# Attention and FFN on eight cores: w1 loads behind three transposing DMAs, later 1/std steps, and first q' blocks in halves

### What does this kernel compute?

```python
def _L0_attn_ref(x, W_qkv, W_out):
    y = jnp.einsum('bsh,oh->bso', x, W_qkv).reshape(*x.shape, 3)
    q, k, v = (y[..., 0], y[..., 1], y[..., 2])
    scores = jnp.einsum('bqh,bkh->bqk', q, k) * scale
    attn = jax.nn.softmax(scores, axis=-1)
    ctx = jnp.einsum('bqk,bkh->bqh', attn, v)
    return jnp.einsum('bsh,oh->bso', ctx, W_out)
...
def _L0_ffn_ref(x, router_w, w1, b1, w2, b2):
    router_probs = jax.nn.softmax(jnp.matmul(xt, router_w), axis=-1)
    top_k_probs, top_k_indices = jax.lax.top_k(router_probs, TOP_K)
    ...
    expert_out = jnp.matmul(jax.nn.gelu(jnp.matmul(xt, w1) + b1), w2) + b2
    out = expert_out * jnp.sum(combine, axis=-1, keepdims=True)
...
x = x + _layernorm(_L0_attn_ref(_layernorm(x), L0_attn_W_qkv, L0_attn_W_out))
x = x + _layernorm(_L0_ffn_ref(_layernorm(x), router_w, w1, b1, w2, b2))
```

### What does the change do?

Three things are moved. The eight w1 loads, of which four were issued before the transposing DMAs of the last tiles and four behind the transpose of tile 15's probabilities, now come in parts behind three transposing DMAs: two behind x2T(0), two behind pT(15), four behind uT(14). The normalising units of the `xr` tiles stand at other places of the order: two, not four, among the last q' group's blocks, and six, not four, among the `bm` blocks. In the first q' group the first three blocks are made in two halves of rows, the first half (tiles 0 and 1) before tiles 2 and 3 are transposed.

```diff
-    def keys4(t, c):
+    def keys4(t, c, n=4):
...
             norm_next()
             norm_apply()
-            transpose_x(2)
-            transpose_x(3)
             am_out(i, 1, b, tok)
...
-    def project_q(g, j, toks):
-        b = next_free()
+    def q_part(g, j, b, t0, n):
+
         for i in range(HC):
             aft = []
             if i == 0:
-                aft = [free[b]] + t_xT[4 * g:4 * g + 4]
-            if g == 0 and j % 4 == 0:
+                aft = t_xT[4 * g + t0:4 * g + t0 + n]
+                if t0 == 0:
+                    aft.append(free[b])
+            if g == 0 and t0 == 0 and j % 4 == 0:
                 aft.append(t_am[j // 4][i])
-            tok = MM(bank[b], am[:, i * H + j * 128:i * H + (j + 1) * 128],
-                     keys4(4 * g, i),
+            tok = MM(bank[b][:, t0 * 128:(t0 + n) * 128],
+                     am[:, i * H + j * 128:i * H + (j + 1) * 128],
+                     keys4(4 * g + t0, i, n),
                      i == 0, i == HC - 1, aft, i == HC - 1)
+        return tok
+
+    def q_out(g, j, b, tok, toks):
...
-    norm_at = {0: (0, 1, 2, 4, 6), 1: (0, 3, 6), 3: (1, 3, 5, 7)}
+    norm_at = {0: (4, 5, 6), 1: (0, 3, 6), 3: (4, 7)}
     for g in range(NQG):
         toks = []
-        for j in range(HC):
-            for k in norm_at.get(g, ()):
-                if k == j:
-                    norm_next()
-            if g == 2 and j == 0:
-                norm_apply()
-            project_q(g, j, toks)
-            for k, at_j in enumerate((1, 3, 5, 6) if g == 0
-                                     else (0, 2, 4, 6)):
-                if g < 3 and j == at_j:
-                    transpose_x(4 * (g + 1) + k)
+        if g == 0:
+            three = [next_free() for j in range(3)]
+            q_part(0, 0, three[0], 0, 2)
+            transpose_x(2)
+            transpose_x(3)
+            norm_next()
+            q_part(0, 1, three[1], 0, 2)
+            q_part(0, 2, three[2], 0, 2)
+            for j, b in enumerate(three):
+                q_out(0, j, b, q_part(0, j, b, 2, 2), toks)
+            transpose_after = (2, 4, 5, 6)
+            norm_next()
+            transpose_x(4)
+        else:
+            transpose_after = (0, 2, 4, 6)
+        if g == 2:
+            norm_apply()
+        for j in range(3 if g == 0 else 0, HC):
+            if j in norm_at.get(g, ()):
+                norm_next()
+            b = next_free()
+            q_out(g, j, b, q_part(g, j, b, 0, 4), toks)
+            if g < 3 and j in transpose_after:
+                transpose_x(4 * (g + 1) + transpose_after.index(j))
...
     for n in range(16):
-        if n in (2, 4, 6, 8):
+        if n in (1, 4, 6, 8, 11, 13):
             norm_next()
-        elif n == 9:
+        elif n == 14:
             norm_apply()
         form_b(n)
...
     rescale(e)
-    for n in range(4):
-        load_w1(n, None)
     context(e - 2)
     copy_u(e - 2)
     transpose_u(e - 2)
     transpose_p(e)
-    for n in range(4, 8):
+    for n in range(2):
+        load_w1(n, t_x2T[0])
+    for n in range(2, 4):
         load_w1(n, t_pT[e])
     out_proj(e - 3)
...
     context(e - 1)
     copy_u(e - 1)
     transpose_u(e - 1)
+    for n in range(4, 8):
+        load_w1(n, t_uT[e - 1])
     out_proj(e - 2)
```

More of the change, by code:

```diff
@@ L239, in keys @@
         return xnT[:, t * H:(t + 1) * H].rearrange("p (c k) -> p c k", c=HC)
-    def keys4(t, c):
-        return xnT[:, t * H:(t + 4) * H].rearrange(
-            "p (t c k) -> p c t k", t=4, c=HC)[:, c]
+    def keys4(t, c, n=4):
+        return xnT[:, t * H:(t + n) * H].rearrange(
+            "p (t c k) -> p c t k", t=n, c=HC)[:, c]
     t_ln = [None] * NKT
```

### What does the profiler show before the change?

How to read it: one execution, slowest core, us unless ns; L and a number is a source line. 1 busy time by engine, 2 the same in 40 slices (tenths; PEclk the granted TensorE clock), 3 DMA queues, 4 the chain that set the end, 5 groups by cost and what they waited for, 6 DMA issues and landing times.

```text
span 1107.7 us, 13844 instructions; the slowest of 8 cores (1103.0 to 1107.7 us)
## 1 busy us (share of the span) xinstructions
PE 1066.6 (96%) x5041; PEld 487.0 (44%) x5120; DVE 344.9 (31%) x709; ACT 314.4 (28%) x512; POOL 96.9 (9%) x171
## 2 busy tenths in 40 slices
PE   5899899999999999999997899999999999999996
PEld 2454344444444444444443344444444444444443
DVE  0653732334333333334333113123003300330033
ACT  0564322233322232233322113302330133013300
POOL 7320000000000000000010112001000000000000
PEclk9999899999999999999999899999999999999999
DMA  9999955432343444433339899943201220120011
GB/s 128 166 183 212 160 149 100 97 83 79 75 105 86 105 106 105 99 85 78 81 78 174 137 202 169 185 135 110 58 1 57 76 58 1 53 78 23 1 45 70
DMA packets 154834, 110.54 MB, mean 100 GB/s; under 512 B 119696, under 2 KB 129936, under 8 KB 154768
## 3 DMA queue, kind: packets, MB, share of 16 engines
q0 software_dynamic: 31120, 62.94, 28.2%
q1 hardware_dynamic: 123648, 46.72, 20.5%
HBM read 88.69 MB, written 25.17 MB: 103 GB/s over the span
## 4 chain that ended last, share of the span: by engine, by line
PE 86%; DMA 9%; DVE 1%; issue 1%; POOL 1%; ACT 0%; DVEq 0%; POOLq 0%; another core or an unknown queue 0%; ACTq 0%; SPq 0%
PE pAll L115 86%; DMA xn<-xr 5%; DMA pT<-pb 3%; DMA wkb<-wk 2%; POOL wkb L109 1%; POOL wqb L109 0%; DVE st L266 0%; DVE st L268 0%; DVE xn L283 0%; DVE pb L539 0%; ACT h1b L733 0%; DVE nmx L508 0%; ACT pb L514 0%; POOL wob L109 0%; POOL xn L109 0%
## 5 line engine op out<-in xcount | busy, mean ns | idle before, releaser
L115 PE MATMUL pAll<-xn,pT 128*128 128x512 bf16 x1006 | 225.2, 382 | 10.2 <-DMA pT<-pb 9.2
L115 PE MATMUL pAll<-xnT,qt 128*128 128x512 bf16 x1024 | 225.3, 379 | 0.0
L115 PE MATMUL pAll<-x2T,w1b 128*128 128x512 bf16 x1002 | 221.1, 379 | 1.2
L115 PEld LDWEIGHTS pAll<-xn,pT 128*128 128x128 bf16 x1024 | 100.8, 99 | 132.4 <-issue 13.5
L115 PEld LDWEIGHTS pAll<-xnT,qt 128*128 128x128 bf16 x1024 | 100.2, 98 | 120.8
L115 PEld LDWEIGHTS pAll<-x2T,w1b 128*128 128x128 bf16 x1024 | 99.7, 98 | 120.0 <-issue 1.1
L508 DVE TENSOR_REDUCE nmx<-pAll 128x1 f32<-128x1024 f32 x64 | 78.0, 1222 | 188.0 <-PE pAll L115 188.0
L514 ACT ACTIVATE pb<-pAll,nmx 128x1024 bf16<-128x1024 f32 x64 | 71.3, 1114 | 169.0 <-DVE nmx L508 169.0
L115 PE MATMUL pAll<-w2b,h1a 128*128 128x512 bf16 x503 | 112.6, 379 | 0.5
L115 PE MATMUL pAll<-w2b,h1b 128*128 128x512 bf16 x501 | 112.4, 379 | 0.6
L851 ACT ACTIVATE x2r<-x2r,nm 128x1024 f32<-128x1024 f32 x15 | 17.2, 1148 | 210.8 <-DVE nm L849 210.8
(11 more groups left out here) (86 smaller groups left out, 588.8 us busy)
## 6 DMA issues: line engine op xcount, KB each, us to landing
xf<-xo POOLq DMA_DIRECT2D x16, 512.0 KB, 4.2
x2s<-xf POOLq DMA_DIRECT2D x16, 512.0 KB, 3.0
w1b<-w POOLq DMA_DIRECT2D x8, 1024.0 KB, 22.2
w2b<-w POOLq DMA_DIRECT2D x8, 1024.0 KB, 34.2
x2r<-x2s POOLq DMA_DIRECT2D x16, 512.0 KB, 4.6
y<-yt SPq DMA_DIRECT2D x15, 512.0 KB, 2.6
xn<-xo POOLq DMA_DIRECT2D x16, 256.0 KB, 30.3
xn<-xr POOLq DMA_DIRECT2D x16, 256.0 KB, 58.0
```

What stands on the lines that cost most here:

```text
L115: e.matmul(o, l, m, start=f, stop=s), after, sig)
```

### What were the times without the change?

| what | value |
|---|---|
| median of 3 runs | 1109.98 us (1109.08 to 1110.36) |
| the profiled execution's time | 1109.26 us |
| its span on the slowest core | 1107.7 us |
| spans of the 8 cores | 1103.0 to 1107.7 us |
| TensorE busy | 1066.6 us (96%) |
| VectorE, ScalarE, GpSimd busy | 344.9, 314.4, 96.9 us |
| read from HBM, written | 88.69 MB, 25.17 MB |
| chain that ended last, TensorE and DMA | 86% and 9% |

### What was expected?

TensorE, busy 1066.6 of 1107.7 us, was taken as the bound, so only its waits and low clock could be won. 12.1 + 7.0 + 1.5 - 2.5 - 2 = 16 us gave 1094 us, range 1087 to 1103.

### What happened to the run time?

Faster: a run takes 0.9% less time than it did.

The changed kernel takes 1099.76 us (median of 4 runs, 1098.06 to 1101.48) against 1109.88 us before (now four runs): a ratio of 0.991, with a 95% interval of 0.9892 to 0.9927. That is 10.1 us less, faster, as forecast, but not by the 16 us of the sum.

The account below looks back on a forecast made before the run.

Parts of the forecast that it names:

- The wait for the transpose of tile 14's probabilities: TensorE's 9.2 us wait for pb(14) into pT and low clock after; w1 loads behind x2T(0) win up to 12.1 us.
- The steps that take 1/std: ScalarE's 1/std steps, waiting for input, hold up the q' copies that free banks; placing them later wins 7.0 us.
- The first q' blocks in halves: Halving the first q' blocks fills 1.2 and 0.6 us of wait, less a little for more matmuls: 1.5 us.
- A new wait of 2 to 3 us for the last transposes into xnT: First tile's last scores want the last xnT transpose about 8 us earlier: a new wait of 2 to 3 us.
- The loads of w1 and w2: Same w1 and w2 bytes in a DMA-full stretch, TensorE some 12 us sooner: 2 us taken off.
- The strongest way to a slower kernel: Delayed w1 loads slow next transposes to 33.6 us; w1, w2 wait 20 us or more, low clock: 1114 us; slower 0.05.

### Why was the prediction right in direction and too large in size?

The main cause of the measured outcome: moving the w1 loads behind the transposing DMAs took a 9.2 us wait of TensorE and the low clock after it away, 12.0 us in all. But the DMA work of w1 and w2, from the issue of the transpose of tile 14's probabilities to the landing of the last w2 tile, then took 148.3 us where it had taken 142.4, and TensorE, 12 us faster over the same stretch, had to wait for w2. On one core, core 0, 5.4 us of wait and a low clock behind it gave 8.5 us back. With half of w2's bytes left out, the w1 move alone was worth 11.7 us (1109.06 to 1097.36 us); with all bytes it was worth 2.9 us (1108.43 to 1105.52). The whole change won 10.1 us; 16 were forecast.

Term by term, first on core 0, the slowest core of the kernel before, from which all the terms of the prediction were read, then as the mean of all eight cores of the two traces:

- **The wait for the transpose of tile 14's probabilities, forecast at 12.1 us with its low clock: right.** From the first context to the first matmul with w2b, TensorE took 537.7 us before (171.76 to 709.48) and 525.7 us after (164.94 to 690.65), 12.0 us less; the mean of the cores is 11.0. The longest landing of such a transpose fell from 33.6 to 13.4 us. That the four w1 loads had slowed it is shown by putting them back with the rest of the change in place: the 9.2 us wait came back, and the longest landing was 33.6 us again. The Trainium skill, "DMA: Bandwidth & Descriptors", in its section on queues, rings and completion order, says that each DMA engine takes turns between the queues it has work for; the trace agrees as far as that a transpose on one queue landed after 33.6 us beside four loads on another and after 7.3 us without them.
- **The steps that take 1/std, moved later so that ScalarE frees the banks, forecast at 7.0 us: right on core 0, too large for most of the others.** From the end of q' (the projected queries) to the first scores, TensorE took 34.3 us before (109.62 to 143.91) and 27.5 us after (108.13 to 135.59), 6.8 us less; the clock stays at 1.00 there. But before the change this stretch took only 29.2 us on the best core, so the gain is 1.7 to 6.8 us, 4.2 in the mean.
- **The first q' blocks in halves, forecast at 1.5 us: right.** From the last matmul of the first product, with the key weights `wkb`, to the end of q' it took 63.7 us before and 61.9 us after, 1.8 us less, with 24 more matmuls; the mean is 2.5. Some 1/std steps moved within this stretch too, and no run has the halves alone.
- **A new wait of 2 to 3 us for the last transposes into xnT (the normalised, transposed x): right.** It measured 1.6 us on core 0 and 2.4 on the slowest core: their last issue stayed at 143.6 to 144.0 us while TensorE came sooner. From the first scores to the first context the mean of the cores is 2.0 us longer.
- **The loads of w1 and w2, for which 2 us were taken off: this is the step that failed in size.** They cost 8.5 us, 6.8 in the mean: on core 0, 5.4 us of wait for the last two w2 tiles and some 3 us because the 16 matmuls behind took 6.4 us instead of 3.45, at a clock of 0.53. The prediction rightly saw that TensorE would come 12 us sooner to loads whose bytes stay. The 2 us were not worked out from rows, and the sum took for granted that the loads at their new places would take no longer. In the trace before, the last w2 tile landed at 721.1 us (issue 666.8 plus 54.3) and was first used at about 733.7 us (709.48 plus seven times 3.45): a slack of 12.6 us, which would just have held the 12.0. But the loads at their new places took 5.9 us longer, and so the last tile came 5.6 us after TensorE asked for it. The lead won earlier, by the 1/std steps and the halves (the front), plays no part in this, since it moves the start of the loads as well: with the front alone the last tile landed 10.5 us sooner and TensorE never waited for it, and with the w1 move alone, without that lead, it came some 6 us late all the same. That the last tile landed at the same moment before and after (721.1 and 720.4 us) is chance: the stretch started 6.6 us sooner and took 5.9 us longer.
- **The strongest way to a slower kernel, that the next transposes would suffer as the old one did and push w1 and w2 behind TensorE by 20 us or more: it came in part, and much smaller.** The transpose of tile 15's probabilities, behind two loads instead of four, landed after 13.4 us on this core, and TensorE waited for it nowhere there; w2 did fall behind TensorE, by 5.6 us.

The means add up to 11.0 + 4.2 + 2.5 - 2.0 - 6.8 = 8.9 us; the first matmuls, which the change leaves alone, ended about 1 us sooner in this execution, so that the spans are 9.9 us shorter in the mean. Against the 16 us of the forecast, the loads are the largest miss, and the 1/std steps, read off the slowest core, the second.

Why the stretch of DMA work grew from some 141 to 148 us is not settled. Its first 16 us, with only transposes under way, had a DMA share of 0.61 to 0.70 after the change. But with two of the w1 loads started 8 us sooner, which filled half of that room, the last w2 tile still landed 148.8 us after the stretch began; the four loads behind the transpose of tile 14's context (`uT`) were then issued at 626.4 us, for 625.8. What those four would do at another place was not tried. The time also does not tell whether the DMA engines or the memory behind them set the rate.

The front's part alone was worth 5.2 us (interval 3.5 to 7.4) and the w1 move alone 2.9 us (2.1 to 4.3); together they won 10.1 us (8.1 to 12.0). Within these intervals the parts add up.

### What carries over to other kernels?

A wait that is taken away wins no more than the slack of the next thing that TensorE will wait for. So for each stream of loads behind the change, work out when the last piece lands and when it is first used. That slack alone does not settle it: a stream whose start moves along with the work in front of it keeps its slack, as with the front alone here, and a stream whose own loads are put elsewhere may take longer, here 148 us for 142. The trace before cannot show the second; it takes a run, or a wide range for that term. Moving loads within a busy stretch moved the wait here; of what was tried, only fewer bytes took it away. And a wait read off the slowest core may be that core's own: look at the same stretch on all cores before pricing it.

### What did the runs show of the hardware that was not expected?

Starting two of eight loads 8 us sooner, in 8 us with a DMA share of 0.61, did not make the stretch up to the last landing any shorter (148.8 for 148.3 us). Leaving out half of w2, 4 MB as stored in bf16 and 8 MB as read in f32, shortened the stretch by 25 to 32 us in three pairs of kernels (148.3 to 120.5, 148.6 to 123.9, 142.4 to 110.1), 6 to 8 us for each MB stored. Of two waits for w2b close to each other on the slowest core, the first, of 2.3 us, was followed by a clock of 1.00 and the second, of 3.7 us, by 0.54.
